# FP4 quantization in a fused attention and feed-forward kernel: 16-tile units, single buffers for the down weights, and 32 slices quantized during attention

**Profile.** One profiled execution on the slowest core, in us unless ns is written; L12 is line 12 of the kernel. 1 busy time (PEld: TensorE's weight loads), 2 busy tenths in 40 slices (PEclk: granted clock), 3 DMA queues, 4 the chain that ended last, 5 costly groups with the idle time before them and its releaser, 6 DMA issues.

```text
span 3414.5 us, 37043 instructions; the slowest of 8 cores (3394.5 to 3414.5 us)
## 1 busy us (share of the span) xinstructions
PE 3242.5 (95%) x12174; PEld 1864.5 (55%) x12174; DVE 1902.4 (56%) x2950; ACT 879.4 (26%) x1118; POOL 131.8 (4%) x273
## 2 busy tenths in 40 slices
PE   7889999989999899999999988999999999999999
PEld 3343333333333333356667656766777777777776
DVE  5665656666666656568889877983136300444000
ACT  1334543554446565421111111110001000000000
POOL 0010000000000000000000011000000000000000
PEclk9999999999999999999999999999999999999999
DMA  4311022201121011324533244323223232223332
GB/s 154 121 41 62 13 66 71 63 13 50 56 62 32 2 52 56 103 91 150 182 127 125 93 140 139 126 87 109 74 79 116 80 108 74 83 77 111 115 120 85
DMA packets 84634, 299.69 MB, mean 88 GB/s; under 512 B 10080, under 2 KB 10464, under 8 KB 79712
## 3 DMA queue, kind: packets, MB, share of 16 engines
q1 hardware_dynamic: 55456, 205.04, 17.7%
q10 hardware_dynamic: 17152, 50.34, 4.8%
q0 software_dynamic: 11840, 41.95, 3.6%
HBM read 241.71 MB, written 55.57 MB: 87 GB/s over the span
## 4 chain that ended last, share of the span: by engine, by line
PE 69%; DVE 13%; ACT 5%; DVEq 5%; issue 4%; DMA 3%; ACTq 1%; SPq 0%; POOLq 0%
PE ps L905 21%; PE ps L927 14%; PE ps L745 13%; PE ps L788 6%; PE ps L765 5%; PE ps L809 3%; DVE mem L1130 3%; ACT mem L1006 3%; PE ps L718 2%; DVE mem L1170 2%; DVE mem L1164 2%; DVEq L1163 2%; DVEq L1128 1%; PE ps L734 1%; PE ps L769 1%
## 5 line engine op out<-in xcount | busy, mean ns | idle before, releaser
L905 PE MATMUL ps<-mem 128*128 128x512 f32 x2816 | 1228.8, 598 | 35.7 <-DVE mem L1384 27.4
L905 PEld LDWEIGHTS ps<-mem 128*128 128x128 f32 x2816 | 881.7, 314 | 382.6 <-issue 65.2
L927 PE MATMUL ps<-mem 128*128 128x512 f32 x1408 | 608.1, 595 | 8.2 <-DMA mem<-wdq 8.2
L927 PEld LDWEIGHTS ps<-mem 128*128 128x128 f32 x1408 | 424.9, 302 | 190.6 <-issue 41.7
L745 PE MATMUL ps<-mem 128*128 128x512 f32 x1104 | 496.4, 601 | 1.1 <-ACT mem L1015 0.7
L1278 DVE TENSOR_REDUCE mem<-mem 128x2 f32<-128x1024 bf16 (+2 forms) x320 | 337.5, 1057 | 241.8 <-ACT mem L1006 229.7
L996 ACT ACTIVATE mem<-mem 128x1024 bf16<-128x1024 f32 (+2 forms) x156 | 139.5, 894 | 954.1 <-DVE mem L1156 954.1
L745 PEld LDWEIGHTS ps<-mem 128*128 128x128 f32 x1104 | 204.3, 190 | 273.5 <-issue 271.9
L1006 ACT ACTIVATE mem<-ps 128x1024 bf16<-128x1024 f32 (+2 forms) x320 | 287.3, 898 | 212.5 <-PE ps L718 195.3
L765 PE MATMUL ps<-mem 64*128 64x512 f32 (+3 forms) x1280 | 303.8, 551 | 26.2 <-DVE mem L1313 14.5
L1015 ACT ACTIVATE mem<-ps 128x1024 f32<-128x1024 f32 (+1 forms) x320 | 279.3, 899 | 74.1 <-PE ps L769 68.3
(11 more groups left out here) (86 smaller groups left out, 1733.5 us busy)
## 6 DMA issues: line engine op xcount, KB each, us to landing
mem<-wgq SPq DMA_DIRECT2D x88, 512.0 KB, 3.8
mem<-wuq SPq DMA_DIRECT2D x88, 512.0 KB, 4.7
mem<-wdq SPq DMA_DIRECT2D x32, 1408.0 KB, 6.6
mem<-wq ACTq DMA_DIRECT2D x32, 512.0 KB, 3.6
mem<-wo ACTq DMA_DIRECT2D x32, 512.0 KB, 3.8
s<-mem ACTq DMA_DIRECT2D x32, 256.0 KB, 3.8
mem<-wd POOLq DMA_DIRECT2D x16, 512.0 KB, 4.6
wdq<-mem POOLq DMA_DIRECT2D x16, 512.0 KB, 3.4
```

Source lines behind the costliest of these rows:

```text
L905: ins = pe.matmul(g_banks(gi)[:, w, :], by_tile(GW[gi % 2][:, w, :], 8)[:, :, i], XB[c % 2][:, i, :], start=(i == 0), stop=(i == 7))
L927: ins = pe.matmul(d_bank(di), w, hq[G_IX[c] % 2][:, i, :], start=(i == 0), stop=(i == NHC - 1))
```

**Timings so far.**

| | us |
|---|---|
| median of 3 runs | 3408.38 |
| lowest to highest | 3406.05 to 3414.7 |
| profiled execution, its own time | 3416.06 |
| profiled execution, span of the slowest core | 3414.5 |
| spans of the 8 cores | 3394.5 to 3414.5 |
| TensorE busy | 3242.5 (95%) |
| VectorE busy | 1902.4 (56%) |
| ScalarE busy | 879.4 (26%) |
| mean granted TensorE clock, all cores | 0.983 to 0.987 |

**Computes.**

```python
def fp4_quant_dequant(x):            # blocks of 16 along the last dim
    xb = x.reshape(shape[:-1] + (shape[-1] // 16, 16))
    scale = jnp.maximum(jnp.max(jnp.abs(xb), axis=-1, keepdims=True) / 6.0, 1e-12)
    xn = xb / scale
    idx = jnp.searchsorted(_MID, jnp.abs(xn))        # 8 levels, 7 midpoints
    return (_GRID[idx] * jnp.sign(xn) * scale).reshape(shape)

def fp4_linear(x, w):
    return jnp.einsum('bsk,nk->bsn', fp4_quant_dequant(x), fp4_quant_dequant(w))

# x: (8, 2048, 1024), causal attention, 16 query heads, 4 KV heads of 64
xn = _layernorm(x, axis=-1)
s = attention_with_layernorm_and_Wo(xn, ...)
h = silu(fp4_linear(xn, w_gate)) * fp4_linear(xn, w_up)   # inner dimension 2816
g = silu(fp4_linear(h, w_down))
return x + s * g
```

**Patch.** The inner dimension, before in groups of 8, 8, 4 and 2 tiles, is now in groups of 16, 4 and 2. A unit of 16 tiles holds each block of 16 in one partition, so its scales need no transposes. Gate and up weights stay in units of 8 tiles of the model dimension. For each of the 8 output chunks the down weights are loaded, quantized and stored in two parts: 16 tiles (1 MB) and 4+2 tiles (384 KB), each part with one buffer of its own, loaded again once its store is complete. Before, they passed in four units through the three rotating buffers. The squares get two larger buffers from the first unit of h or of down weights on. Finally `N_BEFORE` rises from 26 to 32: that many gate and up slices of weights are quantized during attention. The host code lays the weights out by `NGROUPS`.

```diff
-NGROUPS = ((0, 8, 0), (8, 8, 1024), (16, 4, 2048), (20, 2, 2560))
+NGROUPS = ((0, 16, 0), (16, 4, 2048), (20, 2, 2560))
-N_BEFORE = 26
+N_BEFORE = 32
@@ unit_cost
+    if nt == 16:
+        return 6.8 if u[0] == "w" else 8.0, 7.5
     return 1.9 + 0.38 * nt, 0.3 + 0.43 * nt
@@
+J16 = min(j for j, u in enumerate(QU) if u[0] == "h" or (u[0] == "w" and u[1] >= NG))
+    UD_t = [mem[:, 35840:37888], mem[:, 37888:38656]]
+    sd_t = [mem[:, o:o + 1024].bitcast(BF16) for o in (38912, 42752)]
@@ u_flat
-        return U_t[k % 3][:, 0:u_size(k) * 128]
+        if k < NG:
+            return U_t[k % 3]
+        oc, t0, nt = D_UNITS[k - NG]
+        if nt == 16:
+            return UD_t[0]
+        return UD_t[1][:, (t0 - 16) * 128:(t0 - 16 + nt) * 128]
@@ sp_prog, before the loads of down weights of the first D phase
-                        for k in range(NG + 4 * oc, NG + 4 * oc + 4):
-                            sp.wait_ge(ud_out[k % 3], 16 * own(k))
+                        sp.wait_ge(dd_out[0], 16 * (oc + 1))
+                        sp.wait_ge(dd_out[1], 16 * (oc + 1))
@@ pool_prog
+        def load_down(oc, part):
+            if oc > 0:
+                gp.wait_ge(dd_out[part], 16 * oc)
+            gp.dma_start(out=UD_t[part], in_=d_part(wd_d, oc, part)).then_inc(dd_in[part], 16)
-        for k in range(NPRE, len(WUNITS)):
+        for k in range(NPRE, NG):
             gp.wait_ge(u_v, k + 1)
             gp.dma_start(out=u_dram(k, True), in_=u_flat(k)).then_inc(ud_out[k % 3], 16)
-            if k + 3 < len(WUNITS):
+            if k + 3 < NG:
                 load_unit(k + 3)
+            if k == NG - 2:
+                gp.wait_ge(ud_out[(NG - 3) % 3], 16 * own(NG - 3))
+        for k in (NG - 2, NG - 1):
+            gp.wait_ge(ud_out[k % 3], 16 * own(k))
+        load_down(0, 0)
+        load_down(0, 1)
+        for oc in range(8):
+            for part in range(2):
+                gp.wait_ge(u_v, NG + 3 * oc + (1 if part == 0 else 3))
+                gp.dma_start(out=d_part(wdq, oc, part), in_=UD_t[part]).then_inc(dd_out[part], 16)
+                if oc < 7:
+                    load_down(oc + 1, part)
@@ squares
-            if j >= 2:
+            if j == J16:
+                ac.wait_ge(qn_v, j)
+            elif j >= 2:
                 ac.wait_ge(qn_v, j - 1)
@@ maxima
             elif u[0] == "w":
-                ve.wait_ge(ud_in[u[1] % 3], 16 * own(u[1]))
+                oc, t0, _ = D_UNITS[u[1] - NG]
+                ve.wait_ge(dd_in[0 if t0 == 0 else 1], 16 * (oc + 1))
@@ scales
+            if nt == 16:
+                ve.drain()
+                ve.tensor_scalar(bm[j % 2], m0, R6, 1e-12, ALU.mult, ALU.max)
+                ve.drain()
+                ve.reciprocal(rs, bm[j % 2])
+                return
@@ scaled
-            ve.drain()
-            ve.transpose(rs ...)
-            ve.transpose(bm[j % 2] ...)
+            if nt < 16:
+                ve.drain()
+                ve.transpose(rs ...)
+                ve.transpose(bm[j % 2] ...)
```

More of the change, by code:

```diff
@@ L411, in build_nc @@
     ud_in = [sem(f"ud_in{i}") for i in range(3)]
+    dd_in = [sem(f"dd_in{i}") for i in range(2)]
+    dd_out = [sem(f"dd_out{i}") for i in range(2)]
     ud_out = [sem(f"ud_out{i}") for i in range(3)]
@@ L497, in u_dram, with d_part @@
     def u_dram(k, quantized):
[L498 to L502, removed]
+        w, hc = GU_UNITS[k]
+        return ((wgq, wuq) if quantized else (wg_d, wu_d))[w][hc, :, :]
+    def d_part(t, oc, part):
+        return t[oc, :, 0:2048] if part == 0 else t[oc, :, 2048:DI]
     def own(k):
@@ L518, in sq_view @@
         nt = q_view(QU[j])[1]
-        flat = sq_t[j % 2][:, 0:nt * 128]
+        flat = (sq_t if j < J16 else sd_t)[j % 2][:, 0:nt * 128]
         return by_tile(flat, nt) if QU[j][0] == "w" else flat.rearrange("p (i m) -> p i m", m=128)
@@ L1123, in maxima @@
                 ve.wait_ge(u_in[u[1] % 3], 16 * own(u[1]))
+            elif u[0] == "w" and u[1] < NG:
+                ve.wait_ge(ud_in[u[1] % 3], 16 * own(u[1]))
             elif u[0] == "w":
-                ve.wait_ge(ud_in[u[1] % 3], 16 * own(u[1]))
+                oc, t0, _ = D_UNITS[u[1] - NG]
+                ve.wait_ge(dd_in[0 if t0 == 0 else 1], 16 * (oc + 1))
             elif u[0] == "x" and u[1] < 2:
@@ L1147, in scaled @@
             pn = 16 // nt
-            ve.drain()
[L1149 to L1152, removed]
+            if nt < 16:
+                ve.drain()
+                ve.transpose(rs.rearrange("p (b k) -> p b k", k=pn),
+                             rg[:, 0:128 // pn].unsqueeze(2).broadcast_to([128, 128 // pn, pn]))
+                ve.transpose(bm[j % 2].rearrange("p (b k) -> p b k", k=pn),
+                             mg[:, 0:128 // pn].unsqueeze(2).broadcast_to([128, 128 // pn, pn]))
             if u[0] == "x" and u[1] >= 2:
```

**Predicted.** TensorE, waiting for VectorE from the feed-forward part on, was taken to set the end. Stalls +37 (some 80 instead of 43), down-weight wait -11, attention +8: +34 us, 3441; predicted 3438 us, 8 in 10 between 3370 and 3475.

**Outcome.** Change in run time: +1.2%.

| | us |
|---|---|
| before, median of 7 runs | 3411.39 |
| changed, median of 7 runs | 3453.26 |
| ratio, with its 95% interval | 1.0119 (1.0097 to 1.0141) |
| changed, profiled execution, its own time | 3445.9 |
| changed, span of the slowest core | 3444.2 |

The change makes the kernel 1.2% slower, about 41 us by the ratio, although VectorE has 80 us less to do. The ratio, on which later numbers are built, compares only runs in which neither half of the chip ran at a lowered clock, and where a profile was disturbed on one half, a core of the other is read.

The account below looks back on a forecast made before the run.

Parts of the forecast that it names:

- TensorE is bound to VectorE through the gate multiply: Feed-forward part on: TensorE nearly always full, only its waiting for VectorE matters; the old 27.4 us gate-multiply wait cost about 43.
- each output chunk stalls twice, 9 + 8 = 17 us, five times: 85 us: Down weights, single buffers: VectorE waits 9 us for 16 tiles, 8 for the small part; five of seven transitions back to back.
- The 9: Down weights: VectorE's forecast wait in us for the 16-tile part, whose store and load were put at 12 or more.
- two steps of lag, 27 us, are absorbed: Feed-forward: three pairs of PSUM banks let VectorE lag two 13.7 us steps, so about 55 us of stalls reach TensorE.
- an idle microsecond costs 1.3 to 1.6: Feed-forward: TensorE's idle time costs 1.3 to 1.6 times its length, so about 55 us cost some 80.
- the old waits, 43 us for the multiply and 11 for quantized weights, fall away, for 8 us in attention: -46 us: Faster case's terms: without stalls beyond the lag, both feed-forward wait costs vanish for 8 us of attention; about 3362 us.
- the forecast's ratio of 1.6: From 2000 to 2100 us in the kernel before: 47 missing matmul records are 20 us, 1.6 times TensorE's idle time.
- The attention term: Attention: the six added quantization units are new work, TensorE waits are short there; estimated +8 us.
- merging spares 2.5 us for a unit: VectorE: merging 8+8 tiles spares some 2.5 us for each of 16 units before 2300 us.
- -46 and +80: Whole forecast: old waits of 43 and 11 us removed for 8 in attention, against some 80 us from single-buffer stalls.
- The way in which it could have ended faster: Feed-forward: h units between down units, or short trips, keep stalls within 27 us lag; about 3362 us, faster 0.27.

**Why the prediction was right, and which terms were off.**

The measured outcome is 1.2% slower, 3453.26 us, where 3438 was forecast in a range of 3370 to 3475. **The main cause is the single buffer of each part of the down weights.** With a second pair of buffers and nothing else changed, the kernel took 0.9875 of the time of the kernel before instead of 1.0119, 83 us less, and VectorE's 87.4 us of waits for raw down weights went to none. The three rotating buffers of the kernel before had 32.4 us of such waits, so the 83 us are the price of the single buffers against no waits at all, and not against the kernel before. What is left of the change, with the second pair, is 1.25% faster than the kernel before.

- **That TensorE is bound to VectorE through the gate multiply** was right. In the changed kernel TensorE was idle 56.3 us between 1700 and 2100 us: 47.5 waiting for the multiply, 8.8 for evictions by ScalarE. From 1600 us on nothing else held it.
- **That each output chunk stalls twice, 9 + 8 = 17 us, five times: 85 us.** Measured were 87.4 us in 12 waits: five ahead of 16-tile heads, 33.7 us or 6.7 each, and seven ahead of 4-tile heads, 53.7 us or 7.7 each. The trip of the 16-tile part, store and load, was forecast at 12 us or more and took 12.0 on average in these five turns. The 9 was too large because VectorE had more to do meanwhile: of the 13.5 us from the end of one large unit at 1989.1 us to the next one's start at 2002.57, it waited 7.61 and worked 5.9 (a multiply, a short head, a short tail), where the forecast left 3. The large part stalled five times, as forecast, and the small part seven times instead of five. The two errors cancelled, and that the product was right is luck.
- **That two steps of lag, 27 us, are absorbed.** On the slowest core of the changed kernel 87.4 - 56.3 = 31 us were, and on core 2, with 89.9 us of stalls and 63.9 of idle time, 26. The size fits, but not the picture of a reserve that is spent first. With a second buffer for the small part alone VectorE (core 2) still stalled 33.1 us and TensorE waited 18.2 us; with one for the large part alone it was 54.8 and 33.6. So on core 2 15 us were absorbed of 33, 21 of 55 and 26 of 90. Where 33 us stayed, this step of the forecast would have given some 6 us and missed two thirds. Part of the slack is in use without any stall, as the steps are uneven: one takes VectorE 22.4 us where TensorE needs 13.7, and its end held TensorE for 8.31 us in the changed kernel and not at all without stalls.
- **That an idle microsecond costs 1.3 to 1.6.** The changed kernel lost 80 us of records to 56.3 us of idle time, 1.4 times. The granted clock fell with the idle share: 0.93 where TensorE was 91% busy, 0.85 where it was 77% busy, 1.00 in each full stretch. A matmul record takes 592 ns as median and up to 1217, about double. The Trainium skill ("TensorE: Matmul & The Clock Gate", Part 1) has the clock at either 1.2 or 2.4 GHz, low after idleness; these durations agree, and by that the stretch at 0.85 is a mixture of the two levels. Absorbed lag and lost clock nearly offset each other: 83 us of time were lost to 87 us of stalls.
- **That the old waits, 43 us for the multiply and 11 for quantized weights, fall away, for 8 us in attention: -46 us.** The trace of the kernel before has 126 records missing from 1800 to 2400 us, which is these 54 us, 27 of them (12 us) where it waited for quantized weights. (At the forecast's ratio of 1.6 the 8.2 us of that wait would be 13 and not 11.) Measured, with the second pair of buffers: -43 us. So the multiply's waits went only with the second pair; in the changed kernel they grew. The attention term was too large: the first gate matmul began at 1475.9 us instead of 1474.5, and the old kernel with 32 slices in attention was faster by 0.31% (0.18 to 0.44), 11 us, about what the wait for quantized weights cost. How the other 32 us divide between larger units and the room of the second pair no run shows. As an estimate from the run in which 33 us of stalls cost 27 us, the 32.4 us of waits for raw weights in the kernel before could be most of them.
- **That merging spares 2.5 us for a unit.** VectorE's busy time fell from 1902.4 to 1822.5 us with 24 units fewer (156 to 132), 3.3 us each. Four passes over 2048 elements take 2292 ns each instead of twice 1226, which saves 0.64 us. The small operations on scales and their transposes, 1.9 us in each of two units of 8 tiles, become 1.2 us in one unit of 16 and make up the rest. The Trainium skill ("VectorE: DVE Perf Modes", "The TRN2 errata") gives (N + 151)/0.96 ns for an f32 addition of two tensors of N elements a partition, that is 2291 and 1224 ns; the four passes here, which do more arithmetic on two tensors, agree with it. The gain in VectorE's time was real; it could not make up for the waits for data.

As a sum: -43 us to the kernel with the second pair, and +83 us from there for the single buffers, +40 us. These two are differences of the same three measurements, so that they add up to the measured 41 proves nothing; the missing records, 80 us in the changed kernel and none with the second pair, confirm the 83. The forecast had -46 and +80, together +34 us, which from 3408.4 is 3442 us (it wrote 3441, and then forecast 3438). The way in which it could have ended faster, the units of h falling between the down units, came about at two of the seven changes of output chunk. There the 16-tile part didn't stall, but the small part did, because its last unit, of 2 tiles, came behind the units of h. The chunks 0 to 2 and 4 to 7 follow one another directly.

**What to carry to other kernels.**

When a buffer is loaded, quantized in place and stored, count what the engine does between giving the buffer up and wanting it back, and set it against the store and load: here 5.9 us of work against 12.0 us, and one multiply of 0.69 us against 8.2. Where the engine does the time-critical small operation in program order behind such a wait, the wait reaches the engine that sets the time: here 33 us of stalls cost about 27 us, and 87 us about 83, though VectorE was only 62 to 83% busy. Before a buffer count is reduced, look for room that is free only in that stage; here a second pair fitted in the place of a buffer that is loaded later, and turned 1.2% slower into 1.2% faster.

**What was unexpected.**

The lag between the two engines didn't work as a threshold here: by a reserve of 27 us, 33 us of stalls should nearly have vanished, and they cost about 27 us of time. The small part (4+2 tiles), less than half the bytes, was the more expensive of the two to hold in one buffer: giving it a second one took away 54 us of stalls for 3 KB a partition, while the 16-tile part gave 33 us for 8 KB. And the maxima of 16 tiles take 2.29 us on weights, where the 16 numbers lie side by side, but 3.65 to 3.71 us on h, where they lie 512 elements apart (no run changed the layout alone), in these rows of the chain of waits of the changed kernel:

```profile
1749.94 2.29 DVE mem L1164
...
1786.69 3.71 DVE mem L1164
```
